# RWKV block times mixture of experts: the scan carries the distance of the value to the past mean instead of the mean

## The chip, the cores and the metric

One core of one Trainium2 chip runs the whole program. The metric is the device time of one execution in microseconds (us); the median of the runs counts. Engines are named as in the profile: PE (TensorE matmuls), PEld (its weight loads), DVE (VectorE), ACT (ScalarE), POOL (GpSimd), SP (SyncE, which issues the plain transfers). L12 is line 12 of the kernel before.

## The reference, cut to what matters

The input is 16 x 512 x 256 in float32, that is 8192 tokens of C = 256 channels in 16 sequences of 512. One half of the program is an RWKV block over each sequence, the other a mixture of experts over all tokens; their product is added to x. The change is in the recurrence of the RWKV block:

```
def step(carry, kv_t):
    aa, bb, pp = carry
    kt, vt = kv_t
    ww = u + kt
    p = jnp.maximum(pp, ww)
    e1 = jnp.exp(pp - p)
    e2 = jnp.exp(ww - p)
    y = (e1 * aa + e2 * vt) / (e1 * bb + e2)
    ww2 = pp + w
    p2 = jnp.maximum(ww2, kt)
    e1 = jnp.exp(ww2 - p2)
    e2 = jnp.exp(kt - p2)
    return ((e1 * aa + e2 * vt, e1 * bb + e2, p2), y)
...
rwkv = jnp.einsum('btc,oc->bto', sr * att, Wo)
x = x + rwkv
```

aa/bb is the weighted mean of the past values. The output y at a token is a weighted mean of that past mean and of the token's own value. After this come a layer norm, a channel mix (Wfk, relu, square, Wfv, gate Wfr), and the experts.

## The kernel before, in words

The program has two stretches. In the first, 16 rounds (b = 0 to 15) work on one sequence each; in the second, 72 tiles of 128 sorted tokens go through the experts. Every engine has its own instruction stream, written by hand, and semaphores join them.

In a round the channels lie on the partitions, in two chunks (c = 0, 1) of 128 x 512 (time along the free axis). A round of DVE is, in order: `wkv_state(b)` (the scan of the weights' sum, L1309), `embed_scale` (L1407), a slice of the router's work (`extra(b, 0)`), `wkv_gap(b)` (L1316), `embed_shift(b+1)` and `moments1(b+1)` (L1412, L1245, L1249), `gate_out` and `residual2` of round b-2 (L1391, L1398), `wkv_mix(b)` (L1327 to L1356), the next slice of the router, `mix1(b+1)` (L1263, L1268), `residual1(b)` (L1382, then the moments), another slice, `wkv_start(b+1)` (L1295 to L1303), a slice, `mix2(b)` (L1263, L1268, L1287).

`wkv_mix(b)` takes two shares that ACT made with tanh: E1 (share of the new value in the state, L578) and E2 (share of the present value in the output, L581). It computes for both chunks, one operation after the other with the chunks alternating: what is kept of the mean (L1327), the new value's part (L1330), the scan of the mean `yy` (L1334), the value minus the mean (L1339), its product with the output share (L1345), plus the mean (L1350), times the gate into `att` (L1356). Every step waits on a semaphore for the same chunk's step before; the other chunk's instruction lies in between.

A round of PE is: `hidden(b-1)` (L839 to L846), `receptance(b-1)` (L857), the first quarter of `channel_out(b-1)` (L869), the transposes `turn1(b+1)` (L774), the second quarter, `project_out(b)` (L821), a router slice, `project(b+1)` for k and v (L809, four pieces u = 0 to 3 of four matmuls each), a slice, the third quarter, `turn2(b)`, `project(b+1)` for r, the last quarter, a slice. Pieces u = 0, 1, 2 use three banks of `psM`; `project_out` leaves its result in banks 1 and 2, so piece u = 1 waits until `residual1(b)` on DVE (L1382) has read them:

```
if u == 0:
    wait_run(pe, S["kvr_ready"], b * (3 * CH))
    ...
else:
    wait_run(pe, S["x2_done"], b)
```

ACT's round puts the relus and squares of `hidden(b-1)` (L594, L598) around the logarithms (L572) and the tanh shares (L578, L581), with table loads for both; then come `norm1(b+1)` (L508), the transposed affine (L516), the copies of k and v (L555, L553), and the exponentials (L560 to L566).

POOL makes the scales of each layer norm from DVE's moments: `rstd` (L408, L409, L411, L413), four instructions of 128 x 4. `norm1` on ACT waits for them, and the transposes on PE wait for `norm1`. From round 12 on POOL also scatters the sorted list with 16 indirect transfers per round (L401), eight of them ahead of `rstd1(b+1)`.

The slices of the router: statistics and logits in rounds 0 to 2, softmax in 3, a bitwise search in 3 to 10 (L1081 to L1088), selection in 11 (L1106 to L1167), placing and listing from 12 on.

Tiles lie in one `arena` of 30217 floats per partition, cut one after the other. The rings of the second stretch (72 tiles) reuse the front of it, up to `moe_end`.

Of the kernel before, what the change touches and what calls it, by code (L numbers as in the profile page):

```python
# [29 lines left out]
ALU = mybir.AluOpType  # L30
# [8 lines left out]
LIST_ROUND = SELECT_ROUND + 1  # L39
RING = 6  # L40
R_PEXP, R_COUNTS, R_SEL, R_ONEHOT, R_KEPT, R_ALL = 9, 13, 18, 30, 31, 54
WKV_STEPS = 16
PARAMS = ["ln1_w", "ln1_b", "ln2_w", "ln2_b", "decay", "first", "tmk", "tmv", "tmr", "cmk", "cmr"]


# [23 lines left out]
def rwkv_times_moe(nc, x, xT, vec, ln0_w, ln0_b, WkT, WvT, WrT, WoT, WfkT, WfrT, WfvT, Wg, W1, W2,  # L69
                   consts, tile_iota, token_ids, pad_rows, sorted_list, xs_rows, out):  # L70
    T, C = x.shape
    SEQ = 512
    NB = T // SEQ
    CH = C // P
    J = SEQ // P
    NTILE = T // P
    HID = WfkT.shape[1]
    HC = HID // P
    E, _, F = W1.shape
    FK = F // P  # L80
    CAP = max(1, T // E)
# [7 lines left out]
    with ExitStack() as ctx:  # L89
# [3 lines left out]
        def sem(name):  # L93
            return ctx.enter_context(nc.semaphore(name))
# [39 lines left out]
        def part(n):  # L134
            at[0] += n
            assert at[0] <= ARENA
            return arena[:, at[0] - n:at[0]]
# [5 lines left out]
        E1 = part(CH * SEQ).rearrange("p (c t) -> p c t", c=CH)  # L143
        E2 = part(CH * SEQ).rearrange("p (c t) -> p c t", c=CH)
        qb = [part(SEQ) for _ in range(CH)]
        kx = part(CH * SEQ).rearrange("p (c t) -> p c t", c=CH)
        pp = [part(SEQ + 1) for _ in range(CH)]
        lb = [part(SEQ + 1) for _ in range(CH)]
        yy = [part(SEQ + 1) for _ in range(CH)]
        att = part(CH * SEQ).rearrange("p (c t) -> p c t", c=CH)  # L150
        hT = part(CH * (SEQ + 1)).rearrange("p (c t) -> p c t", c=CH)
        hn = part(J * C).rearrange("p (j c) -> p j c", j=J)
        moe_end = at[0]
        x_in = part(J * C).rearrange("p (j c) -> p j c", j=J)
        mixB_r = part(CH * SEQ).rearrange("p (c t) -> p c t", c=CH)
        kf2 = part(HC * SEQ).rearrange("p (h t) -> p h t", h=HC)
        sigf = part(J * C)
        wk, wv, wr, wo, wfr = (part(CH * C).rearrange("p (k n) -> p k n", k=CH) for _ in range(5))
# [69 lines left out]
        S = {n: sem(n) for n in names}  # L228
# [5 lines left out]
        def wait_run(eng, s, value):  # L234


            eng.wait_ge(s, value)
            if not isinstance(value, int):
                eng.sem_inc(S["waited"])
# [728 lines left out]
        def _(v):  # L968

            v.memset(hT[:, :, 0:1], 0.0)  # L970
            for c in range(CH):
                v.memset(pp[c][:, 0:1], -1e38)
                v.memset(lb[c][:, 0:1], 0.0)
                ins = v.memset(yy[c][:, 0:1], 0.0)
            ins.then_inc(S["columns_set"], 1)
            v.wait_ge(S["columns_set"], 1)

            def prepare():
                v.wait_ge(S["decay_exp"], 1)
                v.tensor_scalar(half_w[:], wneg[:], 0.5, None, ALU.mult)  # L980
                v.tensor_scalar(wneg[:], wneg[:], -1.0, None, ALU.mult)
                v.tensor_scalar(half_u[:], vecs[:, :, V["first"]], 0.5, None, ALU.mult)

                v.wait_ge(S["weights_in"], 16 * 4)
                v.tensor_scalar(wo.rearrange("p k n -> p (k n)"), wo.rearrange("p k n -> p (k n)"), 0.125, None, ALU.mult)
                v.tensor_scalar(wfv.rearrange("p k n -> p (k n)"), wfv.rearrange("p k n -> p (k n)"), 0.5, None,
                                ALU.mult)

                v.wait_ge(S["wfk_hi_done"], 1)
                v.tensor_tensor(wfk_lo[:], wfk, wfk_hi[:].bitcast(F32), ALU.subtract).then_inc(S["halved"], 1)  # L990
                v.wait_ge(S["halved"], 1)
# [77 lines left out]
            t_f, bit, cand, kept, cnt = (tiny[:, k:k + 1] for k in range(5))  # L1069
# [220 lines left out]
            def wkv_start(b):  # L1290

                st = Steps(v, S["wkv_step"], WKV_STEPS, b, S["waited"])
                for c in range(CH):
# [24 lines left out]
            def wkv_mix(b):  # L1318

                st = Steps(v, S["wkv_step"], WKV_STEPS, b, S["waited"])  # L1320
                st.k = 2 * CH
                val, r = kvs[:, 1], kvs[:, 2]
                v.wait_ge(S["kvr_ready"], b * (3 * CH) + 3 * CH)
                kept, fresh = [], []
                for c in range(CH):
                    wait_run(v, S["past_done"], b * CH + (c + 1))
                    kept.append(st.then(v.tensor_scalar(pp[c][:, 1:SEQ + 1], E1[:, c], -0.5, 0.5, ALU.mult, ALU.add)))  # L1327
                for c in range(CH):
                    st.wait(kept[c])
                    fresh.append(st.then(v.scalar_tensor_tensor(E1[:, c], E1[:, c], 1.0, val[:, c], ALU.add, ALU.mult)))  # L1330
                means = []
                for c in range(CH):
                    st.wait(fresh[c])
                    means.append(st.then(v.tensor_tensor_scan(yy[c][:, 1:SEQ + 1], pp[c][:, 1:SEQ + 1], E1[:, c],  # L1334
                                                              0.0, ALU.mult, ALU.add)))
                news = []
                for c in range(CH):
                    st.wait(means[c])
                    news.append(st.then(v.scalar_tensor_tensor(val[:, c], val[:, c], 2.0, yy[c][:, 0:SEQ],  # L1339
                                                               ALU.mult, ALU.subtract)))  # L1340
                wait_run(v, S["now_done"], b * CH + CH)
                steps_to = []
                for c in range(CH):
                    st.wait(news[c])
                    steps_to.append(st.then(v.scalar_tensor_tensor(E2[:, c], E2[:, c], 1.0, val[:, c],  # L1345
                                                                   ALU.add, ALU.mult)))
                sums = []
                for c in range(CH):
                    st.wait(steps_to[c])
                    sums.append(st.then(v.scalar_tensor_tensor(E2[:, c], yy[c][:, 0:SEQ], 2.0, E2[:, c],  # L1350
                                                               ALU.mult, ALU.add)))
                if not (isinstance(b, int) and b == 0):
                    wait_run(v, S["o_done"], b)
                for c in range(CH):
                    st.wait(sums[c])
                    v.scalar_tensor_tensor(att[:, c], r[:, c], 1.0, E2[:, c], ALU.add, ALU.mult  # L1356
                                           ).then_inc(S["att_done"], 1)
                st.end()

            def wkv(b, extra, ahead, further):  # L1360
                wkv_state(b)
                if ahead:
                    embed_scale(b + 1)
                extra(b, 0)
                wkv_gap(b)
                if ahead:
                    embed_shift(b + 1)
                    moments1(b + 1)
                    if further:
                        fetch(b + 2)  # L1370
                if not (isinstance(b, int) and b < 2):
                    gate_out(b - 2)
                    residual2(b - 2)
                wkv_mix(b)
                extra(b, 1)
# [59 lines left out]
            statistics(3, 1, 1)  # L1435
            mix1(0)
            prepare()
            v.wait_ge(S["pow_ready"], 16)
            fetch(1)
# [125 lines left out]
```

## Time and profile before

| | us |
|---|---|
| median of 3 runs | 1156.54 |
| lowest, highest run | 1156.45, 1160.71 |
| the profiled execution, its own time | 1161.18 |
| its span (first to last instruction) | 1159.4 |
| PE busy | 1060.0 (91% of the span) |
| DVE busy | 877.5 (76%) |
| ACT busy | 629.0 (54%) |
| POOL busy | 360.2 (31%) |

The 16 rounds fill the first 866 us of the span, the experts the rest. The profile is of one execution. Busy times are of the whole span; what a change in one place is worth is read from the chain of waits and from the time line around that place.

### The profile page before, as it was taken

Reading aid. Unit: us, or ns where it says so; the run is one execution under the profiler, and the core shown is the slowest. Engines: PE = TensorE matmul, PEld = TensorE weight load, DVE = VectorE, ACT = ScalarE, POOL = GpSimd, SP = SyncE. Lnnn points to the kernel's source line nnn. Section 1 sums busy time; section 2 is a strip of 40 time slices with the busy share of each in tenths; the row PEclk is TensorE's granted clock in tenths of the full one; section 3 lists DMA queues with packets and bytes.
Section 4 is the critical chain, followed back from the end, with each engine's and each line's share of the span. In section 5 each row is a group of like instructions: output and inputs, shape, how many; then the busy total and the mean of one; then the engine's idle time right before and its main releaser. Section 6 shows DMA issues by size and latency. Waiting matters only on the chain.

```text
span 1159.4 us, 19493 instructions
## 1 busy us (share of the span) xinstructions
PE 1060.0 (91%) x5152; PEld 839.0 (72%) x5153; DVE 877.5 (76%) x1988; ACT 629.0 (54%) x1085; POOL 360.2 (31%) x403
## 2 busy tenths in 40 slices
PE   5559999999999999999998798989889999999997
PEld 5247787776777767767775567667769888888886
DVE  4788888989889888898898968786416666666664
ACT  1538484775857758568583557648234334334332
POOL 2134213011000100010000446364316556555553
PEclk9969999999999999999998899999899999999999
DMA  9334231101101011010110101050143233333220
GB/s 321 114 120 133 93 98 47 56 1 55 37 17 54 0 54 54 0 54 17 37 55 0 44 12 55 1 164 20 62 153 92 94 96 96 98 98 93 90 74 15
DMA packets 60055, 80.44 MB, mean 69 GB/s; under 512 B 7775, under 2 KB 47328, under 8 KB 60003
## 3 DMA queue, kind: packets, MB, share of 16 engines
q1 hardware_dynamic: 48658, 54.69, 14.6%
q0 software_dynamic: 11360, 25.32, 7.3%
q8 instruction: 17, 0.28, 0.1%
q14 instruction: 20, 0.16, 0.0%
HBM read 56.78 MB, written 26.49 MB: 72 GB/s over the span
## 4 chain that ended last, share of the span: by engine, by line
PE 58%; DVE 13%; ACT 12%; issue 10%; POOL 4%; DMA 1%; SPq 0%; DVEq 0%; ACTq 0%; POOLq 0%
PE psKV L869 13%; PE psM L937 12%; PE psM L809 10%; PE psM L948 5%; PE psR L948 5%; DVE arena L1268 3%; ACT arena L594 3%; PE psM L821 2%; ACT arena L598 2%; POOL sorted_list L401 2%; PE psT L774 2%; PE psT L927 2%; PE psR L730 1%; PE psM L839 1%; PE psM L846 1%
## 5 line engine op out<-in xcount | busy, mean ns | idle before, releaser
L869 PE MATMUL psKV<-arena 128*128 128x256 f32 x1024 | 237.6, 387 | 3.0 <-ACT arena L598 1.4
L869 PEld LDWEIGHTS psKV<-arena 128*128 128x128 f32 x1024 | 195.2, 194 | 42.8 <-issue 14.8
L809 PE MATMUL psM<-arena 128*128 128x512 f32 x384 | 174.4, 601 | 6.6 <-DVE arena L1268 5.6
L408 POOL TENSOR_SCALAR lnw<-mv 128x4 f32<-128x4 f32 x32 | 11.6, 361 | 496.6 <-DVE mv L1249 496.3
L937 PE MATMUL psM<-arena 128*128 128x128 f32 x1152 | 144.2, 279 | 0.1
L937 PEld LDWEIGHTS psM<-arena 128*128 128x128 f32 x1152 | 135.7, 193 | 4.1 <-issue 1.8
L684 ACT ACTIVATE arena<-arena,info_t 128x256 f32<-128x256 f32 x72 | 43.2, 600 | 169.1 <-DVE info_t L1469 169.1
L809 PEld LDWEIGHTS psM<-arena 128*128 128x128 f32 x384 | 70.7, 192 | 87.9 <-issue 86.3
L460 POOL DMA_INDIRECT out_dram<-arena,out_idx x72 | 88.4, 1228 | 97.6 <-DVE row_idx L1464 83.8
L508 ACT ACTIVATE arena<-s_ring,cf 128x256 f32 (+1 forms) x128 | 66.3, 590 | 79.0 <-POOL cf L413 79.0
L1268 DVE SCALAR_TENSOR_TENSOR arena<-arena,vecs 128x512 f32<-128x512 f32 x160 | 108.7, 746 | 0.0
L839 PE MATMUL psM<-mix_hi,wfk_hi 128*128 128x512 f32 x256 | 104.3, 408 | 1.9 <-ACT mix_hi L587 0.8
L401 POOL DMA_INDIRECT sorted_list<-info_cur,place_cur x64 | 71.1, 1111 | 98.3 <-DVE info_cur L1225 79.4
L841 PE MATMUL psM<-mix_hi,wfk_lo 128*128 128x512 f32 x256 | 100.6, 393 | 0.0
L594 ACT ACTIVATE arena<-psM 128x512 f32<-128x512 f32 x128 | 74.1, 590 | 42.7 <-PE psM L846 42.7
L555 ACT ACTIVATE arena<-psM 128x512 f32<-128x512 f32 x64 | 36.5, 588 | 105.6 <-PE psM L809 105.6
L1263 DVE TENSOR_TENSOR arena<-arena 128x512 f32<-128x512 f32 x64 | 42.5, 690 | 64.0 <-ACT arena L516 64.0
L857 PE MATMUL psM<-arena 128*128 128x256 f32 x256 | 64.5, 396 | 24.5 <-ACT arena L594 24.4
L1477 DVE COPY arena<-arena 128x1024 f32 x72 | 50.3, 699 | 45.7 <-issue 41.9
L516 ACT ACTIVATE arena<-psT,vecs 128x512 f32<-128x512 f32 x64 | 46.3, 774 | 68.3 <-PE psT L774 68.3
L846 PE MATMUL psM<-mix_lo,wfk_hi 128*128 128x512 f32 x256 | 79.8, 393 | 0.1
L598 ACT ACTIVATE arena<-arena 128x512 f32<-128x512 f32 x128 | 76.5, 626 | 0.0
(191 smaller groups left out, 2012.7 us busy)
## 6 DMA issues: line engine op xcount, KB each, us to landing
desk<-in_x SPq DMA_DIRECT2D x16, 512.0 KB, 4.9
arena<-in_x SPq DMA_DIRECT2D x16, 512.0 KB, 3.6
desk<-in_xT SPq DMA_DIRECT2D x16, 512.0 KB, 4.7
xs_rows<-arena SPq DMA_DIRECT2D x16, 512.0 KB, 3.0
xs_rows<-s_ring SPq DMA_DIRECT2D x16, 512.0 KB, 3.0
desk<-in_W SPq DMA_DIRECT2D x8, 512.0 KB, 7.9
arena<-in_W SPq DMA_DIRECT2D x8, 512.0 KB, 7.9
out_dram<-arena,out_idx POOLq DMA_INDIRECT x72, 2.8
```

The source lines that it names most:

```text
L401: pool.indirect_dma_start(sorted_list[:, :], bass.IndirectOffsetOnAxis(place_cur[:, j:j + 1], axis=0), info_cur[:, j, :], None).then_inc(S ...
L460: pool.indirect_dma_start(out[:, :], bass.IndirectOffsetOnAxis(out_idx[i][:, 0:1], axis=0), out_t[i], None, bounds_check=T - 1, oob_is_err ...
L594: act.activation(kf2[:, h], psM[:, h % 3, :], ACT.Relu).then_inc(S["relu_done"], 1)
L598: act.activation(kf2[:, h], kf2[:, h], ACT.Square).then_inc(S["sq_done"], 1)
L809: ins = pe.matmul(psM[:, u % 3, :], w[:, k, c * P:(c + 1) * P], mixA[:, m, k, :], start=(k == 0), stop=(k == CH - 1))
L839: pe.matmul(psM[:, h % 3, :], wfk_hi[:, k, n], mix_hi[:, k, :], start=(k == 0), stop=False)
L841: pe.matmul(psM[:, h % 3, :], wfk_lo[:, k, n], mix_hi[:, k, :], start=False, stop=False)
L846: ins = pe.matmul(psM[:, h % 3, :], wfk_hi[:, k, n], mix_lo[:, k, :], start=False, stop=(k == CH - 1))
L869: ins = pe.matmul(psKV[:, j // 2, (j % 2) * C:(j % 2 + 1) * C], kf2[:, h, j * P:(j + 1) * P], wfv[:, h, :], start=(h == 0), stop=(h == HC ...
L937: ins = pe.matmul(psM[:, i % 2, f * P:(f + 1) * P], w1_t[i % 2][:, k, f * P:(f + 1) * P], xnT[i % 2][:, k, :], start=(k == 0), stop=(k == ...
L948: ins = pe.matmul(y_ps[i % 2], hT_t[i % 2][:, f, :], w2_sb[:, ds(w + f * C, C)], start=(f == 0), stop=(f == FK - 1))
L1268: ins = v.scalar_tensor_tensor(dst[:, c], dmix[:, c], vecs[:, c, V[m]:V[m] + 1], hT[:, c, 0:SEQ], ALU.mult, ALU.add)
```

## The change

The scan no longer carries the past mean m(t) but the distance of the value to it, d(t) = v(t) - m(t). With kept(t) the share of the mean that stays, d(t+1) = (v(t+1) - v(t)) + kept(t) * d(t), and the output is 2 v + (E2 - 1) d up to a factor. So DVE takes the steps of the value (one subtraction of 511 elements), scans them, and needs one multiplication and one addition for the output. `yy` falls away: `lb` takes the scan's result, and `att` and everything behind it in the arena moves forward by 1026 floats. `x_in` is moved into the part that the rings may reuse. The factor on Wo goes from 0.125 to 0.25, and `WKV_STEPS` from 16 to 14 per round.

```diff
-WKV_STEPS = 16
+WKV_STEPS = 14
...
-        yy = [part(SEQ + 1) for _ in range(CH)]
         att = part(CH * SEQ).rearrange("p (c t) -> p c t", c=CH)
         hT = part(CH * (SEQ + 1)).rearrange("p (c t) -> p c t", c=CH)
         hn = part(J * C).rearrange("p (j c) -> p j c", j=J)
+        x_in = part(J * C).rearrange("p (j c) -> p j c", j=J)
         moe_end = at[0]
-        x_in = part(J * C).rearrange("p (j c) -> p j c", j=J)
...
-                v.memset(lb[c][:, 0:1], 0.0)
-                ins = v.memset(yy[c][:, 0:1], 0.0)
+                ins = v.memset(lb[c][:, 0:1], 0.0)
...
                 for c in range(CH):
                     st.wait(kept[c])
-                    fresh.append(st.then(v.scalar_tensor_tensor(E1[:, c], E1[:, c], 1.0, val[:, c], ALU.add, ALU.mult)))
-                means = []
-                for c in range(CH):
-                    st.wait(fresh[c])
-                    means.append(st.then(v.tensor_tensor_scan(yy[c][:, 1:SEQ + 1], pp[c][:, 1:SEQ + 1], E1[:, c],
-                                                              0.0, ALU.mult, ALU.add)))
-                news = []
-                for c in range(CH):
-                    st.wait(means[c])
-                    news.append(st.then(v.scalar_tensor_tensor(val[:, c], val[:, c], 2.0, yy[c][:, 0:SEQ],
-                                                               ALU.mult, ALU.subtract)))
+                    steps.append(st.then(v.tensor_tensor(E1[:, c, 1:SEQ], val[:, c, 1:SEQ], val[:, c, 0:SEQ - 1],
+                                                         ALU.subtract)))
+                dist = []
+                for c in range(CH):
+                    st.wait(steps[c])
+                    dist.append(st.then(v.tensor_tensor_scan(lb[c][:, 1:SEQ + 1], pp[c][:, 0:SEQ], E1[:, c],
+                                                             0.0, ALU.mult, ALU.add)))
                 wait_run(v, S["now_done"], b * CH + CH)
-                steps_to = []
-                for c in range(CH):
-                    st.wait(news[c])
-                    steps_to.append(st.then(v.scalar_tensor_tensor(E2[:, c], E2[:, c], 1.0, val[:, c],
-                                                                   ALU.add, ALU.mult)))
+                back = []
+                for c in range(CH):
+                    st.wait(dist[c])
+                    back.append(st.then(v.scalar_tensor_tensor(E2[:, c], E2[:, c], -1.0, lb[c][:, 1:SEQ + 1],
+                                                               ALU.add, ALU.mult)))
                 sums = []
                 for c in range(CH):
-                    st.wait(steps_to[c])
-                    sums.append(st.then(v.scalar_tensor_tensor(E2[:, c], yy[c][:, 0:SEQ], 2.0, E2[:, c],
+                    st.wait(back[c])
+                    sums.append(st.then(v.scalar_tensor_tensor(E2[:, c], val[:, c], 2.0, E2[:, c],
                                                                ALU.mult, ALU.add)))
```

## Rows read from the trace of the kernel before

**Rows 1.** The page, part 1: busy time, share of the span, instructions.

```profile
PE 1060.0 (91%) x5152; PEld 839.0 (72%) x5153; DVE 877.5 (76%) x1988; ACT 629.0 (54%) x1085; POOL 360.2 (31%) x403
```

**Rows 2.** Windows: stretch, length, busy PE, PEld, DVE, ACT, POOL; clock, DMA, GB/s.

```profile
120.00:171.80 51.80, 51.58 (x250) 40.34 (x249) 44.86 (x104) 31.99 (x55) 12.57 (x18) 1.00 0.30 93
427.76:475.30 47.54, 45.66 (x194) 34.02 (x194) 41.51 (x87) 32.01 (x55) 4.56 (x8) 1.00 0.10 33
```

**Rows 3.** Chain of waits in round 7: start us, length us, what.

```profile
449.73 1.28 ACT L578
...
468.45 1.23 DVE s_ring L1382
...
469.81 5.39 PE psM L809 x12
```

**Rows 4.** Time line of DVE in round 7: start us, length us, what.

```profile
453.36 1.28 DVE L1330 SCALAR_TENSOR_TENSOR arena<-arena 128x512 f32<-128x512 f32 x2
454.56 2.33 DVE L1334 TENSOR_TENSOR_SCAN arena<-arena 128x512 f32<-128x512 f32 x2
456.81 1.27 DVE L1339 SCALAR_TENSOR_TENSOR arena<-arena 128x512 f32<-128x512 f32 x2
...
460.40 1.28 DVE L1356 SCALAR_TENSOR_TENSOR arena<-arena 128x512 f32<-128x512 f32 x2
```

**Rows 5.** Groups by line, DVE: busy us, mean ns of one, idle before.

```profile
L1316 DVE TENSOR_TENSOR arena<-arena 128x512 f32<-128x512 f32 x32 | 20.7, 687 | 14.8 <-ACT arena L572 14.8
...
L1330 DVE SCALAR_TENSOR_TENSOR arena<-arena 128x512 f32<-128x512 f32 x32 | 20.5, 681 | 0.0
```

**Rows 6.** Time line of PE, projections of rounds 2, 3, 4, 7 and 10.

```profile
179.70 7.11 PE L809 MATMUL psM<-arena 128*128 128x512 f32 x16
...
230.22 7.28 PE L809 MATMUL psM<-arena 128*128 128x512 f32 x16
...
277.57 7.49 PE L809 MATMUL psM<-arena 128*128 128x512 f32 x16
...
467.70 1.96 PE L809 MATMUL psM<-arena 128*128 128x512 f32 x4
...
562.82 7.49 PE L809 MATMUL psM<-arena 128*128 128x512 f32 x16
```

**Rows 7.** Time line of round 11, PE and DVE; idle before in brackets.

```profile
606.68 3.62 PE L821 MATMUL psM<-arena 128*128 128x256 f32 x16
...
610.94 1.21 DVE L1382 TENSOR_TENSOR s_ring<-s_ring,psM 128x1024 f32<-128x1024 f32 x1
...
621.71 2.07 PE L762 MATMUL psR<-desk,cst 128*128 128x512 f32 x2 [4.09 <-DVE desk L1156]
```

**Rows 8.** Time line of round 0: POOL, DVE, ACT and PE.

```profile
59.94 2.96 POOL L408 TENSOR_SCALAR lnw<-mv 128x4 f32<-128x4 f32 x1 [26.37 <-DVE mv L1249]
...
64.09 5.59 POOL L411 TENSOR_TENSOR cf<-lnw,minus_half 128x4 f32<-128x4 f32 x1
...
67.53 1.29 DVE L1356 SCALAR_TENSOR_TENSOR arena<-arena 128x512 f32<-128x512 f32 x2
...
72.12 1.97 PE L774 MATMUL psT<-cst,arena 128*128 128x128 f32 x8 [12.77 <-ACT arena L508]
...
74.94 1.36 DVE L1263 TENSOR_TENSOR arena<-arena 128x512 f32<-128x512 f32 x2 [3.97 <-ACT arena L516]
```

**Rows 9.** Time line of round 13: POOL and DVE.

```profile
709.42 1.35 POOL L401 DMA_INDIRECT sorted_list<-info_cur,place_cur  x1 [0.30 <-issue]
...
713.61 1.27 POOL L411 TENSOR_TENSOR cf<-lnw,minus_half 128x4 f32<-128x4 f32 x1 [0.18 <-POOL lnw L409]
...
715.06 0.20 POOL L413 TENSOR_TENSOR cf<-lnw,cf 128x4 f32<-128x4 f32 x1 [0.18 <-POOL cf L411]
...
716.32 1.28 DVE L1356 SCALAR_TENSOR_TENSOR arena<-arena 128x512 f32<-128x512 f32 x2
...
725.82 1.22 DVE L1382 TENSOR_TENSOR s_ring<-s_ring,psM 128x1024 f32<-128x1024 f32 x1 [0.67 <-PE psM L821]
```

More of the change, by code:

```diff
@@ L984, in prepare @@
                 v.wait_ge(S["weights_in"], 16 * 4)
-                v.tensor_scalar(wo.rearrange("p k n -> p (k n)"), wo.rearrange("p k n -> p (k n)"), 0.125, None, ALU.mult)
+                v.tensor_scalar(wo.rearrange("p k n -> p (k n)"), wo.rearrange("p k n -> p (k n)"), 0.25, None, ALU.mult)
                 v.tensor_scalar(wfv.rearrange("p k n -> p (k n)"), wfv.rearrange("p k n -> p (k n)"), 0.5, None,
@@ L1323, in wkv_mix @@
                 v.wait_ge(S["kvr_ready"], b * (3 * CH) + 3 * CH)
-                kept, fresh = [], []
+                kept, steps = [], []
                 for c in range(CH):
@@ L1329, in wkv_mix @@
                     st.wait(kept[c])
-                    fresh.append(st.then(v.scalar_tensor_tensor(E1[:, c], E1[:, c], 1.0, val[:, c], ALU.add, ALU.mult)))
-                means = []
+                    steps.append(st.then(v.tensor_tensor(E1[:, c, 1:SEQ], val[:, c, 1:SEQ], val[:, c, 0:SEQ - 1],
+                                                         ALU.subtract)))
+                dist = []
                 for c in range(CH):
-                    st.wait(fresh[c])
-                    means.append(st.then(v.tensor_tensor_scan(yy[c][:, 1:SEQ + 1], pp[c][:, 1:SEQ + 1], E1[:, c],
-                                                              0.0, ALU.mult, ALU.add)))
-                news = []
-                for c in range(CH):
-                    st.wait(means[c])
-                    news.append(st.then(v.scalar_tensor_tensor(val[:, c], val[:, c], 2.0, yy[c][:, 0:SEQ],
-                                                               ALU.mult, ALU.subtract)))
-                wait_run(v, S["now_done"], b * CH + CH)
-                steps_to = []
-                for c in range(CH):
-                    st.wait(news[c])
-                    steps_to.append(st.then(v.scalar_tensor_tensor(E2[:, c], E2[:, c], 1.0, val[:, c],
-                                                                   ALU.add, ALU.mult)))
+                    st.wait(steps[c])
+                    dist.append(st.then(v.tensor_tensor_scan(lb[c][:, 1:SEQ + 1], pp[c][:, 0:SEQ], E1[:, c],
+                                                             0.0, ALU.mult, ALU.add)))
+                wait_run(v, S["now_done"], b * CH + CH)
+                back = []
+                for c in range(CH):
+                    st.wait(dist[c])
+                    back.append(st.then(v.scalar_tensor_tensor(E2[:, c], E2[:, c], -1.0, lb[c][:, 1:SEQ + 1],
+                                                               ALU.add, ALU.mult)))
                 sums = []
                 for c in range(CH):
-                    st.wait(steps_to[c])
-                    sums.append(st.then(v.scalar_tensor_tensor(E2[:, c], yy[c][:, 0:SEQ], 2.0, E2[:, c],
+                    st.wait(back[c])
+                    sums.append(st.then(v.scalar_tensor_tensor(E2[:, c], val[:, c], 2.0, E2[:, c],
                                                                ALU.mult, ALU.add)))
```

## The prediction

> **What bounds the kernel now.** I began with the busy times of the page: PE is busy 91% of the span, DVE 76% [rows 1]. That is an average over unlike stretches, so I cut the first 866 us into rounds. The second stretch (the experts) holds nothing of the change.
>
> The windows show two kinds of round. Rounds 1 and 2 take 51.80 us each with PE busy 51.58; rounds 4 to 10 take 47.5 us with PE busy 45.66, so PE is idle 1.9 us there [rows 2]. In both DVE has several us to spare in sum, but it works in one fixed order, so what counts is where someone waits for it.
>
> The chain of waits in round 7 answers that, and it is tempting: ACT's table load ahead of the tanh shares, then DVE without a break from the start of `wkv_mix` to the end of L1382 (468.45 + 1.23 = 469.68), then PE's projection pieces u = 1 to 3 at 469.81 [rows 3]. `wkv_mix` lies wholly on this chain. A chain tells only what came last, though, not by how much. PE's own time line tells that: piece u = 0 starts at 467.70, and four matmuls of this kind take a quarter of the undisturbed group, (7.11 - 0.2)/4 = 1.7 us, so PE could have begun u = 1 at about 469.4 [rows 6]. It waits 0.4 us there, no more.
>
> The whole group says the same without a model of starts: 16 matmuls take 7.11 us in round 2, where nobody waits, 7.28 in round 3, and 7.49 in rounds 4 to 10, seven groups, the first and the last of which are shown [rows 6]. The excess is 0.17 and 0.38 us. The rest of PE's idle time in such a round comes before, where `receptance` and `channel_out` wait for relus and squares on ACT; ACT gets there late because logarithms, shares and two table loads stand in its queue, and none of that waits for `wkv_mix` of its round.
>
> **The change, part by part.**
>
> *Removed on DVE:* two of 14 instructions. The new order per chunk is tensor_scalar, subtraction, scan, and three scalar_tensor_tensor, where there were four and no subtraction. A tensor_tensor of 512 elements takes 687 ns, a scalar_tensor_tensor 681 [rows 5], so the subtraction replaces L1330 at no cost, with one wait as before. The scan keeps its shape and is priced as L1334. What is left out is one pair; pairs start 1.20 us apart (453.36 to 454.56) although a pair is busy 1.28 [rows 4], so `wkv_mix` ends 1.2 us sooner. Bounds: 1.1 to 1.36 us. In 16 rounds DVE loses 19 us of work. The chunks still alternate, so each wait still has the other chunk's instruction over it. The output share (`now_done`) is now awaited two instructions before; in round 7 ACT's table load starts at 449.73 and four tanh follow it at once, done by about 454 [rows 3], and DVE asks at 456.8 [rows 4], so that is free.
>
> *Rounds 4 to 10:* DVE reaches L1382 1.2 us sooner, but PE's `project_out` ends at 467.7, just in time (L1382 then runs about 467.8 to 469.0), and PE begins u = 1 at 469.4, its own time. Gain: 7 x 0.38 = 2.7 us (with the 0.4 of the starts, 2.8). What is late next is PE itself, back to its waits for ACT. The other 0.8 us of each round become idle time of DVE.
>
> *Round 3:* 7.28 - 7.11 = 0.2 us.
>
> *Round 11:* DVE works on without a break through the selection (L1156), and PE stands idle 4.09 us for it at L762 [rows 7]. Here DVE is the bound, but L1382 in the middle needs `project_out`, which ends at 606.68 + 3.62 = 610.30; DVE starts L1382 at 610.94. Of the 1.2 us it can use 0.6.
>
> *Rounds 1, 2:* nothing, no wait. *Rounds 12 to 15:* DVE comes to L1382 idle and waits for PE (0.67 us in round 13) [rows 9]; the chain there goes over POOL's scatters and scales. Nothing.
>
> *Round 0* is the place that no list by line shows. POOL's `rstd1(1)` falls into `wkv_mix(0)`. Its L408 takes 2.96 us and its L411 5.59, 64.09 to 69.68, where round 13's L411 takes 1.27. The last L1356 ends at 67.53 + 1.29 = 68.82: L411 ends 0.9 us after DVE's last two-input instruction, less than the whole of its own time in round 13. PE has then been idle 12.77 us for `norm1`, and DVE 3.97 [rows 8]. So POOL was held out while `wkv_mix` ran, and a `wkv_mix` 1.2 us shorter lets it in 1.2 us sooner: gain 1.2 us, bounds 0 and 4.3 (5.59 less 1.27, if it gets in as in round 13).
>
> The Trainium skill has the rule for this in "SBUF — State Buffer", section "Who interferes with whom": a DVE instruction with two SBUF inputs contends with a GpSimd instruction that reads SBUF, and the one that starts first has the shared port for its whole instruction. The trace agrees in round 0, and only in part in round 13, where L411 gets in between two such instructions after a fraction of a us. By the rule the new subtraction (two SBUF inputs, as L1330) holds POOL out no less than L1330 did.
>
> *Moved:* `yy` is gone and the tiles behind it start 1026 floats lower. `att` lay behind three pairs of tiles of 513 floats already, and its 16 matmuls take 3.62 us [rows 7]; I cost the shift at nothing, with 1 us either way for the loads and stores of `x_in`. `x_in` under the rings is read last long before they are filled. The factor 0.25 changes no time, one memset fewer per chunk at the start lies under the first transfers.
>
> *Sum:* 2.7 + 0.2 + 0.6 + 1.2 = 4.7 us off the profiled execution's own 1161.18 us (span 1159.4 and 1.8 around it). The median of the runs is 1156.54, 4.6 us below that execution. Taken off the median: 1151.9 us.
>
> **The rivals.**
>
> *A, the chain is believed:* all of 1.2 us in rounds 3 to 11 and 0, that is 10 x 1.2 = 12 us, 1144.5. For it: the chain. Against it: PE's group is only 0.38 us long in excess.
>
> *B, POOL gets in at once:* L411 of round 0 behaves as in round 13, 4.3 us instead of 1.2, 3.1 beyond the forecast: 1148.8. For it: round 13's row. Against it: instructions of the same kind, L1339 to L1356, held POOL through before [rows 8].
>
> *C, the median runs never had the hold:* the 4.3 us of hold are nearly the 4.6 us by which the profiled execution is above the median. Then round 0 gives nothing, and the gain is 3.5: 1153.0. If besides u = 1 finds another wait (for the copies of k on ACT), some 1 us is left: 1155.5.
>
> *D, slower:* the hold of round 0 comes to rounds 12 to 14. There POOL's scatters and scales lie on the chain, and DVE's `wkv_mix` runs beside them. In round 13, POOL has 5.84 us of work from 709.42 to the end of L413 (715.26) [rows 9]; held until `wkv_mix` ends (716.32 + 1.28 - 1.2 = 716.4) and then as long at work as before, it ends at 722.2, 7.0 us later. Three rounds: 21 us, less 4.7, gives 1172.8. It decides from 1.6 us of hold per round. Against it: up to L1334 each instruction stands where it stood, and the later ones are of the same kind as before. By the skill's rule named above the holds could be this long wherever the two engines meet, since it speaks of whole instructions only.
>
> *E, nothing:* the subtraction costs more than L1330, by 0.4 us each (a 511-element operand that starts one element in); then the 1.2 us shrink to 0.4 and the gain to 0.4 + 0.3 + 1.5 or so: 1154.5.
>
> **How the numbers follow.** Forecast with C's first half (gain 3 to 6 us): 0.55. E and C's second half (gain 0 to 3): 0.18. B: 0.16. A: 0.07. D: 0.04. The predicted time is that of the likeliest case, 1151.9. Range: A's end and D's are left out but for a part; B's 1148.8 less 2.3 us, about half of what the three runs lie apart (1156.45 to 1160.71), gives 1146.5, and above, no gain at all and a us of the address shift give 1157.5. A measurement of this kernel tells about 0.5% from no change, 5.8 us: faster means below 1150.8. That is B, A and a small part of the forecast's case (0.05): 0.28. Slower means above 1162.3: 0.04. Same: 0.68.
>
> **What would show it.** `wkv_mix` 1.2 us shorter in every round; the projection groups of rounds 4 to 10 at 7.1 us instead of 7.49 and rounds of 47.2 instead of 47.5 us; L1382 with a short idle before it that ends with PE's L821; the idle time before L762 at 3.5 us; in round 0 L411 ending 1.2 us sooner after a hold that ends with L1356. The prediction is wrong if the rounds 4 to 10 shorten by over 0.6 us (a wait for DVE upstream of PE that I took for ACT's), or if POOL's instructions in rounds 12 to 14 grow.

## The result, and the profile after

| | before | changed |
|---|---|---|
| median, 20 runs each, in turn on the same chips | 1161.22 us | 1156.47 us |
| lowest to highest | 1156.23 to 1163.48 | 1151.99 to 1159.48 |
| ratio, 95% interval | | 0.9961 (0.9947 to 0.9975) |
| span of the profiled execution | 1159.4 us | 1157.2 us |

The change takes off 0.39%, some 4.5 us (4.75 between the medians). It is less than 0.5%, and the interval, 0.14% to either side, still excludes no change. The kernel before had shown 1156.54 us in its first 3 runs; over 20 it is 1161.22. Its runs lie apart by 7 us, those of the changed kernel by 7.5, and a good part of that has causes that the traces show.

Line numbers of the changed kernel are lower by 1 in the code of POOL, ACT and PE, by 2 in that of DVE up to `wkv_mix`, and by 6 behind it. The rows, the prediction and the expectations call one search round "round 7" (its scan starts at 454.56 us before). Counted by the scans of `wkv_mix` it is b = 8. Rounds 4 to 10 are alike within 0.05 us in each kernel, so nothing hangs on it, and the name is kept. The windows of one round of each kind, columns as in [rows 2]:

```profile
119.00:170.92 51.92, 51.71 (x250) 40.30 (x249) 43.78 (x102) 31.93 (x55) 13.14 (x18) 1.00 0.29 93
...
465.50:512.72 47.22, 45.50 (x195) 34.04 (x194) 40.41 (x84) 32.03 (x54) 4.57 (x8) 1.00 0.10 33
```

DVE is busy 1.1 us less per round. Round 1 is no shorter for it, a search round falls from 47.54 to 47.22. The time line of DVE in this round 7, to be held against [rows 4]:

```profile
450.44 0.76 DVE L1325 TENSOR_SCALAR arena<-arena 128x512 f32<-128x512 f32 x2
451.11 1.28 DVE L1328 TENSOR_TENSOR arena<-arena 128x511 f32<-128x511 f32 x2
452.31 2.33 DVE L1333 TENSOR_TENSOR_SCAN arena<-arena 128x512 f32<-128x512 f32 x2
454.56 1.26 DVE L1339 SCALAR_TENSOR_TENSOR arena<-arena 128x512 f32<-128x512 f32 x2
455.75 1.29 DVE L1344 SCALAR_TENSOR_TENSOR arena<-arena 128x512 f32<-128x512 f32 x2
456.95 1.28 DVE L1350 SCALAR_TENSOR_TENSOR arena<-arena 128x512 f32<-128x512 f32 x2
458.16 0.15 DVE L1079 TENSOR_SCALAR desk<-desk 128x1 int32<-128x1 int32 x1
...
465.75 1.22 DVE L1376 TENSOR_TENSOR s_ring<-s_ring,psM 128x1024 f32 x1 [0.66 <-PE psM L820]
```

The subtraction takes the place of L1330 with the same 1.28 us for a pair and 1.20 to the next start; from L1330's to the last pair's start it was 7.04 us (453.36 to 460.40) and is 5.84. New is the bracket in the last row: DVE now waits 0.66 us for PE. PE's projection groups of rounds 2, 3, 4 and 11, against [rows 6] and [rows 7]:

```profile
178.81 7.11 PE L808 MATMUL psM<-arena 128*128 128x512 f32 x16
...
229.41 7.03 PE L808 MATMUL psM<-arena 128*128 128x512 f32 x16
...
276.57 7.11 PE L808 MATMUL psM<-arena 128*128 128x512 f32 x16
...
607.42 7.03 PE L808 MATMUL psM<-arena 128*128 128x512 f32 x16
617.98 2.08 PE L761 MATMUL psR<-desk,cst 128*128 128x512 f32 x2 [3.53 <-DVE desk L1154]
```

7.49 has become 7.11 in all seven search rounds: piece u = 1 no longer waits there. PE's idle time before the ones-matmul of round 11 fell from 4.09 to 3.53 us. The chain of waits shows the same from another side. In rounds 4 to 10 it ran over DVE for 17 us of each round; now it stays on PE and ACT (columns as in [rows 3]):

```profile
451.88 2.00 PE psM L856 x8
454.01 3.71 PE psKV L868 x16
458.59 3.47 PE psKV L868 x16
462.06 3.46 PE psM L820 x16
465.63 6.97 PE psM L808 x16
```

And round 0, against [rows 8], time lines of POOL and DVE:

```profile
59.84 2.96 POOL L407 TENSOR_SCALAR lnw<-mv 128x4 f32<-128x4 f32 x1 [25.62 <-DVE mv L1247]
...
64.00 4.39 POOL L410 TENSOR_TENSOR cf<-lnw,minus_half 128x4 f32<-128x4 f32 x1
...
66.23 1.29 DVE L1350 SCALAR_TENSOR_TENSOR arena<-arena 128x512 f32<-128x512 f32 x2
...
73.64 1.36 DVE L1261 TENSOR_TENSOR arena<-arena 128x512 f32<-128x512 f32 x2 [3.96 <-ACT arena L515]
```

POOL's power takes 4.39 us instead of 5.59. It still ends 0.9 us after DVE's last product, which ends 1.2 us sooner relative to the start of `wkv_mix`.

Where the two profiled executions stand to each other, as the start before minus the start after: at round 0's projections 1.6 us (80.71, 79.07), at round 1's 1.0, at round 4's (277.57, 276.57) 1.0, at round 10's (562.82, 559.96) 2.9, at L762 of round 11 (621.71, 617.98) 3.7, at round 12's projections 3.3, and at the end 2.2. The loss from 1.6 to 1.0 and the last two steps lie outside the change, in stretches where PE's granted clock fell, of which the section on the hardware tells. This is why the spans of two single executions (2.2 us apart) say less than the medians.

### The profile page after: what moved, and what is told of

It is laid out like the page before. It is cut to its first block, busy times and chain, and to the rows that moved or that the text cites. A ratio compares the mean times of both kernels' runs of the same rounds, so it can differ in the third digit from the quotient of the medians.

```text
span 1157.2 us, 19431 instructions
## 1 busy us (share of the span) xinstructions
PE 1060.0 (92%) x5152; PEld 838.7 (72%) x5153; DVE 859.1 (74%) x1954; ACT 628.9 (54%) x1085; POOL 364.8 (32%) x403
## 4 chain that ended last, share of the span: by engine, by line
PE 69%; ACT 12%; DVE 8%; issue 5%; POOL 4%; DMA 1%; SPq 0%; ACTq 0%; DVEq 0%; POOLq 0%
PE psKV L868 17%; PE psM L936 12%; PE psM L808 11%; PE psM L947 5%; PE psR L947 5%; PE psM L820 4%; ACT arena L593 3%; PE psT L773 3%; PE psM L856 2%; POOL sorted_list L400 2%; PE psT L926 2%; ACT arena L597 2%; PE psR L729 2%; PE psM L838 2%; PE psM L845 2%
## 5 line engine op out<-in xcount | busy, mean ns | idle before, releaser
L407 POOL TENSOR_SCALAR lnw<-mv 128x4 f32<-128x4 f32 x32 | 11.6, 361 | 493.7 <-DVE mv L1247 493.5
L459 POOL DMA_INDIRECT out_dram<-arena,out_idx x72 | 92.3, 1282 | 95.2 <-DVE row_idx L1458 81.9
```

Of the source, the lines that this page charges most:

```text
L459: pool.indirect_dma_start(out[:, :], bass.IndirectOffsetOnAxis(out_idx[i][:, 0:1], axis=0), out_t[i], None, bounds_check=T - 1, oob_is_err ...
```

## The experiments

Times are compared with runs of the kernel before on the same chip. The rounds that the table shows are the round called 7 in each kernel's own profile, from the start of one projection group to the next.

| run | ratio (95%) | round 7 us | its projection group us | POOL's power, round 0 |
|---|---|---|---|---|
| before (first profile) | 1 | 47.56 | 7.49 | 5.59 |
| changed | 0.9961 (0.9947 to 0.9975) | 47.22 | 7.11 | 4.39 |
| e1, one pair added | 0.9982 (0.9962 to 1.0002) | 47.58 | 7.46 | 5.59 |
| e2, two pairs added | 1.0129 (1.0087 to 1.0172) | 48.78 | 8.66 | 1.33 |
| e3, one more pair out | 0.9935 (0.9911 to 0.9960) | 47.24 | 7.11 | 3.18 |
| e4, squares first | 0.9854 (0.9820 to 0.9889) | 46.36 | 7.48 | 1.33 |
| e5, the same on the kernel before | 0.9993 (0.9974 to 1.0012) | 47.53 | 8.72 | 5.59 |
| e6, statistics first | 0.9959 (0.9945 to 0.9973) | 47.21 | 7.11 | 1.01 |
| e7, both orders | 0.9886 (0.9871 to 0.9900) | 46.36 | 7.48 | 1.01 |
| e8, changed again | 0.9977 (0.9958 to 0.9995) | 47.22 | 7.11 | 1.33 |
| e9, e10, before again, one execution each | | 47.55, 47.56 | 7.50, 7.50 | 5.59, 5.59 |
| e11, before, statistics first | 0.9985 (0.9971 to 0.9999) | 47.55 | 7.51 | 1.01 |
| e12, changed, statistics first | 0.9948 (0.9930 to 0.9966) | 47.24 | 7.11 | 1.01 |

### e1 to e3: more and less work on DVE

```diff
+                for spare in (qb, [kx[:, 0], kx[:, 1]])[:1]:
+                    for c in range(CH):
+                        v.tensor_tensor(spare[c], val[:, c], pp[c][:, 0:SEQ], ALU.mult)
                 sums = []
```

> The changed kernel with one pair of products (tensor_tensor, 128x512, two SBUF inputs, result unused) added to wkv_mix between back and sums in every round: DVE gets its 1.2 us per round back, layout and formula stay new. Theory (DVE had only 0.3 to 0.4 us to give in rounds 4 to 10, 0.6 in round 11, 1.2 in round 0): all that comes back, rounds 4 to 10 return from 47.23 to 47.55 us, rounds 1 and 2 stay at 51.8, POOL's power in round 0 returns from 4.39 to 5.6 us; time about that of the kernel before (ratio 1.000, within 0.0015). Rival (the gain comes from the layout or from the subtraction itself): the time stays with the changed kernel, ratio 0.996.

In e2 the slice behind the bracket is `[:2]`, so the loop adds two pairs.

> The same with two added pairs per round, 2.4 us more than the changed kernel. Theory: from the kernel before on, DVE is the bound of rounds 4 to 10, so the second pair costs its full 1.2 us there (48.75 us a round) where the first cost 0.3; rounds 1 and 2 still hide it (slack 1.45 us before). Sum against the kernel before: 7 x 1.2 + round 3's, 11's and 0's 1.2 each = 12 us, ratio 1.010. Rival (PE bounds the rounds on both sides, the gain was something else): 47.3 to 47.6 us a round, ratio below 1.004.

In e3 the product with the output share is left out (it computes something else, and only its time counts), the next step waits for the scan, and `WKV_STEPS` is 12:

```diff
-                back = []
-                for c in range(CH):
-                    st.wait(dist[c])
-                    back.append(st.then(v.scalar_tensor_tensor(E2[:, c], E2[:, c], -1.0, lb[c][:, 1:SEQ + 1],
-                                                               ALU.add, ALU.mult)))
                 sums = []
                 for c in range(CH):
-                    st.wait(back[c])
+                    st.wait(dist[c])
```

> The changed kernel without the pair that multiplies the distance by the output share (the output is then 2 v + E2, so this part of the computation is left out): another 1.2 us per round off DVE. Theory: rounds 4 to 11 gain nothing more (47.23 us), only round 0 gives another 1.2 us (POOL's power 3.2 us instead of 4.39); ratio to the kernel before 0.995. Rival A (the chain is believed, DVE still bounds): rounds of 46.0 us, ratio 0.986.

Time lines of PE in round 7 of e1, e2 and e3, in this order:

```profile
466.30 7.46 PE L808 MATMUL psM<-arena 128*128 128x512 f32 x16
```

```profile
471.02 1.96 PE L808 MATMUL psM<-arena 128*128 128x512 f32 x4
474.29 5.39 PE L808 MATMUL psM<-arena 128*128 128x512 f32 x12 [1.31 <-DVE s_ring L1379]
```

```profile
464.07 7.11 PE L808 MATMUL psM<-arena 128*128 128x512 f32 x16
```

The same 1.2 us of DVE's work, three times over, costs a search round nothing (e3 to changed, 47.24 and 47.22), 0.36 us (changed to e1) and 1.20 us (e1 to e2). That is the shape of two bounds with a corner between them: the change stands 0.8 us beyond the corner, the kernel before 0.4 us in front of it. In e2 PE's wait has its name, L1379, `residual1`. Rounds 1 and 2 stay at 51.9 us in all three. In round 0 POOL's power follows `wkv_mix` in steps of 1.2 us, e1 to changed to e3: 5.59, 4.39, 3.18. In e2 it was not held (1.33 us).

e1's ratio, 0.9982, lies below the theory's 1.000 and just outside the 0.0015 that it allowed, though the interval (to 1.0002) holds 1.000; its profile has the rounds of the kernel before. The layout is then not what made the changed kernel's rounds shorter. e2's 1.0129 is above the 1.010 that was expected, with four runs of its own; the interval holds 1.010.

### e4 and e5: what is late next, and whether the change opened it

On ACT the last two relus and three squares of the channel mix go between the past shares and the present shares:

```diff
-                shares(b)
+                past_shares(b)
                 if ffn:
                     relus(b - 1, 6, 7)
                     squares(b - 1, 5, 6, 7)
+                now_shares(b)
```

> The changed kernel, on ACT the last two relus and three squares moved between the past shares and the present shares (DVE asks for the present shares 3 us later than for the past ones). Theory (after the change PE's waits for ACT's relus and squares bound the rounds, and DVE has 0.8 us idle): PE starts receptance's second half and channel_out 1.2 us sooner; rounds 1 and 2 go from 51.8 to 50.7 us, rounds 4 to 10 are held by DVE's 0.8 us of slack and go from 47.23 to 46.4; sum 6 to 9 us under the changed kernel, ratio to the kernel before 0.989. Rival (the rounds are bound elsewhere, or DVE waits for the present shares): no gain beyond 1 us, ratio 0.996.

> ACT's order of the run before this one (relus 6, 7 and squares 5 to 7 ahead of the present shares), but on the kernel before, with its longer wkv_mix. Theory (DVE's chain from the past shares to u = 1 bounds rounds 4 to 10 there, so PE's earlier start only makes it wait longer): rounds 4 to 10 stay at 47.5 us, the projection groups grow from 7.49 to about 8.4 us, rounds 1 and 2 fall to 51.3; sum 1 to 3 us, ratio 0.998. Rival (the order on ACT gains the same on either kernel, the two are independent): rounds of 46.7 us, ratio 0.990.

The time line of ACT in round 7 of e4, and then PE's in e5:

```profile
437.21 1.34 ACT L577 ACTIVATE arena<-arena,half_w 128x512 f32<-128x512 f32 x2
438.45 1.06 ACT L595 ACTIVATE arena<-psM 128x512 f32<-128x512 f32 x2
439.41 1.66 ACT L599 ACTIVATE arena<-arena 128x512 f32<-128x512 f32 x3
440.97 1.32 ACT L582 ACTIVATE arena<-arena,half_u 128x512 f32<-128x512 f32 x2
```

```profile
465.69 1.96 PE L812 MATMUL psM<-arena 128*128 128x512 f32 x4
469.02 5.39 PE L812 MATMUL psM<-arena 128*128 128x512 f32 x12 [1.37 <-DVE s_ring L1385]
```

The same edit takes 0.86 us off a search round of the changed kernel and nothing off one of the kernel before (47.53, as expected; its projection group grew to 8.72 us where 8.4 were expected), where PE arrives 1.2 us sooner and stands 1.37 us before `residual1`. So most of DVE's saved time, 0.8 of 1.2 us per search round, had gone into DVE's own idle time, and it could be had by moving PE's bound. In e4 the projection group is 7.48 us again: DVE is the bound once more. Rounds 1 and 2 gained 0.6 us each, on either kernel, where 1.1 were expected for e4. e5's ratio, 0.9993, is above the 0.998 that was expected: in its profile the 1.2 us of rounds 1 and 2 are lost again from round 12 to 13, which takes 1.7 us more (see the section on the hardware; e4 and e7 lose the same there). e4's ratio of 0.9854 contains luck (four runs, round 0 not held in the profile); e7 below has 0.9886 for the same order.

### e6 to e12: POOL and `wkv_mix` in round 0

In round 0 the router's statistics (one SBUF input each) go ahead of `wkv_mix`:

```diff
-                wkv_mix(b)
-                extra(b, 1)
+                if isinstance(b, int) and b == 0:
+                    extra(b, 1)
+                    wkv_mix(b)
+                else:
+                    wkv_mix(b)
+                    extra(b, 1)
```

> The changed kernel, in round 0 the router's statistics (one SBUF input, so nothing that holds POOL out) ahead of wkv_mix. Theory (in round 0 POOL's scales are held out by wkv_mix's instructions, in some executions and not in others): POOL's power takes 1.0 us in this profile, the scales are ready before wkv_mix starts, DVE then goes from wkv_mix to mix1 without the idle 4 us; the highest runs fall away, the median is 2 to 4 us under the changed kernel's, ratio 0.993. Rival (the long POOL instruction is slow for a reason of its own, such as first use of code): L410 still takes over 4 us, ratio 0.996.

e7 has both orders on the changed kernel; e8, e9 and e10 are the two kernels unchanged; e11 and e12 put the statistics first in each.

> The changed kernel with both reorders (ACT's squares ahead of the present shares, round 0's statistics ahead of wkv_mix). Theory: rounds 4 to 10 at 46.4 us and no hold in round 0; ratio 0.985 to 0.987, with a smaller spread of the runs. Rival (the two gains overlap in round 0): 0.989.

> The changed kernel once more, unchanged, for the length of POOL's power in round 0 in another execution and for the spread of the runs. Theory (whether POOL gets in is settled anew in each execution): the power takes either 4.39 us or 1.3 us here, and the latter comes with a span about 4 us shorter up to round 1. Rival (it is fixed by the program): 4.39 us again. Ratio 0.996 either way.

> The kernel before once more, unchanged, one look. Theory: POOL's power in round 0 is held (5.6 us, mix1 starts at about 74.9 us) or not (1.3 us; mix1 then follows the statistics without a wait, at about 70.7 us, 1.2 us later than in the changed kernel's free execution). Rival (the kernel before is always held, and the change is what lets POOL in): 5.6 us.

> A second look at the kernel before, with the same two answers as the first.

> The kernel before with round 0's statistics ahead of wkv_mix, so that no execution holds POOL out. Theory: it is 2 to 4 us under the kernel before's median (ratio 0.997), with a small spread, and the same reorder on the changed kernel (run next) is 4.2 us below it: 1.2 in round 0, 0.2 in round 3, 7 x 0.31 in rounds 4 to 10, 0.6 in round 11. Rival (round 0's gain hangs on the hold): the two are 3.0 us apart.

> The changed kernel with the statistics first, again, for the comparison with the run before on the same chip. Theory: ratio to the kernel before 0.993 to 0.996, 4.2 us under the other.

The time lines of POOL and DVE in round 0 of e8, which is the changed kernel itself:

```profile
59.69 0.35 POOL L407 TENSOR_SCALAR lnw<-mv 128x4 f32<-128x4 f32 x1 [26.34 <-DVE mv L1247]
60.10 0.27 POOL L408 TENSOR_SCALAR lnw<-mv 128x4 f32<-128x4 f32 x1
60.46 1.33 POOL L410 TENSOR_TENSOR cf<-lnw,minus_half 128x4 f32<-128x4 f32 x1
61.87 0.79 POOL L412 TENSOR_TENSOR cf<-lnw,cf 128x4 f32<-128x4 f32 x1
...
69.44 1.28 DVE L1261 TENSOR_TENSOR arena<-arena 128x512 f32<-128x512 f32 x2
```

The same program, and the four instructions end at 62.7 instead of 68.7 us; `mix1` starts at 69.44 without a wait, not at 73.64. So for the changed kernel the hold is settled in each execution, not by the program. With the statistics first, the power takes 1.01 us in all four profiles, and DVE does not wait ahead of `mix1`. Of the ten profiles with the old order, seven were held and three free (e2, e4, e8). All three free ones have the new formula. The old formula was held in all four of its profiles (before, e5, e9, e10). Whether it, too, can be free is therefore not shown, and it is not excluded that the change opened the free case. Against that speaks the spread of the kernel before: in the 20 runs of the result none lies between 1158.62 and 1160.34 us, six lie below and fourteen above, and on the chip of e11 its 21 runs span 9.5 us, the 12 of e11 3.4.

e11 and e12 compare the change with this lottery taken out: medians 1158.14 (1156.89 to 1160.27, 12 runs) and 1154.20 us (1152.61 to 1155.62, 10 runs), 3.9 us apart where 4.2 were expected and the rival had 3.0; the ranges don't overlap. Time lines of round 0, e11 and then e12:

```profile
59.42 0.20 POOL L408 TENSOR_SCALAR lnw<-mv 128x4 f32<-128x4 f32 x1 [24.33 <-DVE mv L1249]
...
59.96 1.01 POOL L411 TENSOR_TENSOR cf<-lnw,minus_half 128x4 f32<-128x4 f32 x1
...
70.37 1.29 DVE L1263 TENSOR_TENSOR arena<-arena 128x512 f32<-128x512 f32 x2
```

```profile
60.40 0.20 POOL L407 TENSOR_SCALAR lnw<-mv 128x4 f32<-128x4 f32 x1 [26.50 <-DVE mv L1247]
...
60.94 1.01 POOL L410 TENSOR_TENSOR cf<-lnw,minus_half 128x4 f32<-128x4 f32 x1
...
70.15 1.29 DVE L1261 TENSOR_TENSOR arena<-arena 128x512 f32<-128x512 f32 x2
```

Round 0 gives its 1.2 us here as well, though nothing is held: from POOL's first instruction to the start of `mix1` it is 70.37 - 59.42 = 10.95 us in e11 and 70.15 - 60.40 = 9.75 in e12, since DVE itself is then the bound. What the reorder brings the changed kernel is small in the median: e6 was expected at a ratio of 0.993 and has 0.9959, and on the same chip e6 is at 1152.77 us and e8 at 1153.94. It takes away the slow end of the runs: e6 lies between 1152.03 and 1154.99 us (4 runs), e8 between 1150.27 and 1159.15 (12 runs). e8, the changed kernel itself on another chip, has a ratio of 0.9977 (3.0 us), above the first 0.9961; the intervals overlap.

e7 is the best of all: 1143.92 us (1142.69 to 1144.20, 4 runs), 1.1% under the kernel before. The rival had 0.989, which fits better than the theory's 0.985 to 0.987; e4's profile was free in round 0, so part of what e4 and e6 gained may be the same 4 us.

## Why the prediction was right or wrong

**The numbers.** 4.7 us off were forecast; 4.5 (by the ratio) to 4.75 (between medians) were measured at first, 3.0 with e8's runs, and 3.9 with round 0's statistics first. The interval, 0.9947 to 0.9975, leaves 2.9 to 6.2 us, so that the first figures meet the forecast within 0.2 us is in part luck.

Two steps failed. The first is "Taken off the median: 1151.9 us". The term that the gain is subtracted from, 1156.54, was the median of three runs and 4.7 us too low: with 20 runs it is 1161.22, next to the profiled execution's 1161.18 that the prediction had beside it. 1161.22 less 4.7 gives 1156.5, and 1156.47 was measured, 4.6 above the predicted 1151.9. The second is "A measurement of this kernel tells about 0.5% from no change, 5.8 us". By it a forecast gain of 4.7 us was counted as "same", with 0.68. The measured interval reaches 1.6 us to either side of the gain and stays clear of zero. So the gain is small, 0.39%, but the likeliest class, no change that can be told, was the wrong one.

Why the three runs lay low: two were short executions and one was long (1160.71). A difference of about 4 us is what held and free make of round 0, and the clock adds to it (below). Which of the two made these runs short no trace shows, as none of them was profiled. The medians of the kernel before in the three later comparisons, 1158.97, 1156.94 and 1160.53 us (15 to 23 runs each), differ as much, but are each of another chip.

**DVE's price.** `wkv_mix` is 1.2 us shorter, the subtraction costs what L1330 cost, and the chunks still cover each other's waits. Right, and rival E is out. (The old order had five scalar_tensor_tensor per chunk, four of them behind the scan; the prediction's "four" leaves out L1330, which it replaces. Two of 14 instructions fewer is right.)

**Rounds 4 to 10.** Priced at 7 x 0.38 = 2.7 us, measured 7 x 0.31 = 2.2 (47.54 to 47.23). The wait itself went whole, 7.49 to 7.11, but the rest of each round grew by 0.07 us (see the layout below). The place of the corner is shown by e1 to e3. Rival A, that all of the 1.2 us count because `wkv_mix` lies on the chain, is refuted by the 0.31 us themselves and by e3, where 1.2 us less again gave nothing.

**Rounds 3 and 11.** 0.2 and 0.6 us priced; the group of round 3 fell by 0.25 us, PE's idle time in round 11 by 0.56, and DVE waits for PE at L1376 as was said.

**Round 0.** 1.2 us priced and measured. That POOL is held out by the row of `wkv_mix`'s instructions is shown by e1 and e3 (1.2 us of work, 1.2 us of hold) and by e6 (statistics with one SBUF input beside it instead, no hold). Rival B, that POOL gets in at once, does happen with the new formula, in three of six profiles, and in e8 it is the same program that was held at first. Whether the old formula can be free too stays open. The forecast did not see that one program can do either. Rival C's reading of the 4.6 us between the profiled execution and the median may point at the right cause. Its conclusion, that round 0 then gives nothing, does not hold where nothing is held (e11 and e12: 1.2 us); an execution of the kernel before that is free in its own order was not profiled.

**Rounds 12 to 15.** No hold was added, rival D did not come. POOL's power in round 13 takes 1.27 us as before, and in e8 too.

**The layout, priced at nothing.** The rounds that the change should not touch are longer in the seven profiles with the shifted tiles and the old ACT order: rounds 1 and 2 at 51.9 us instead of 51.83 to 51.87, round 12 at 48.21 to 48.23 instead of 48.15 to 48.18. Sixteen matmuls of `channel_out` take 3.47 us from start to start instead of 3.45. That is 0.04 to 0.09 us a round, 1 us in all. The prediction had the shift at nothing; its "1 us either way" was for the loads and stores of `x_in`, another thing. e1 shows that it isn't the missing pair; whether it is the address of `kf2`, `wfv` or `att`, no run tells.

## What to carry to other kernels

A stretch of the chain of waits tells who came last, not by how much. Before an instruction on it is priced, the second to last arrival is looked for: here the length of a group of matmuls beside its undisturbed twin gave 0.38 of 1.2 us, and the rest became idle time that another reorder (e4) turned into a gain. If the runs of a kernel lie apart by as much as the change is worth, a profile shows only one of the cases, and three runs give no median to subtract from. It takes many runs, and the cause is looked for in an instruction whose length differs between two profiles of one program.

## What the runs showed of the hardware

POOL's four small instructions beside DVE's `wkv_mix` end after 9 us or after 3, in the same program. In the free case each still waits a little: 0.35 us for 0.20, 1.33 for 1.01, where the second figure is that with the statistics beside it. The Trainium skill, "SBUF — State Buffer", section "Who interferes with whom", has the port as a lock for a whole instruction. The free case agrees: each of these waits is shorter than one of DVE's instructions there (0.6 us for a subtraction). In the held case the waits are longer than one instruction. POOL's power starts within the pair of L1339 and ends 0.9 us after the last product, so it is passed over by four (e3), six (changed) or eight (before, e1) DVE instructions in a row, and in e8 it got in behind one. POOL's first instruction, L407 in the changed kernel, starts beside a tensor_scalar with one SBUF input and takes 2.96 us there, through the subtractions and the first scan. What decides between the two cases no run shows: POOL starts 0.12 us behind the tensor_scalar in both (59.84 and 59.72 held, 59.69 and 59.57 free).

A PE that arrives sooner can lose by its clock. In round 13 of e7, PE reaches the transposes sooner and stands idle for POOL's scales a little longer. Time lines of PE, e7 and then e8:

```profile
698.98 1.07 PE L776 MATMUL psT<-cst,arena 128*128 128x128 f32 x8 [2.71 <-ACT arena L507]
699.88 5.31 PE L871 MATMUL psKV<-arena 128*128 128x256 f32 x16
```

```profile
708.67 1.07 PE L773 MATMUL psT<-cst,arena 128*128 128x128 f32 x8 [1.48 <-ACT arena L507]
709.57 3.63 PE L868 MATMUL psKV<-arena 128*128 128x256 f32 x16
```

In e8, behind 1.48 us of idle time, the granted clock is 1.00 from 700 to 716 us, which is 2.4 GHz throughout. In e7, behind 2.71 us, it is 0.72 from 699 to 702 us and 0.85 from 702 to 708, so part of that time is at 1.2 GHz, and the 16 matmuls take 1.7 us more. Round 12 to 13 is 49.9 us in e4, e5 and e7 instead of 48.2.

The clock also makes two executions of one kernel differ. From 865 to 885 us, the start of the experts, it was 0.91 in the kernel before, 0.86 in the changed one and 1.00 in e8. By this and by the same kind of loss in round 12 the changed kernel's profiled execution gave back 1.5 of its 3.7 us. From 90 to 110 us it was 0.91 in both first profiles and 1.00 in e9 and e10, the kernel before again: the projections of rounds 0 and 1 are 47.16 us apart in the first profile of the kernel before and 45.52 in these two, with POOL held in all three. So the hold of round 0 is not the only thing by which two runs of one kernel differ.
